# Routing's match: one comparison per pick with a scalar per partition, in place of one over three picks

**Profiler page.** One profiled execution on the slowest core, in us unless ns is written; L12 is line 12 of the kernel. 1 busy time (PEld: TensorE's weight loads), 2 busy tenths in 40 slices (PEclk: granted clock), 3 DMA queues, 4 the chain that ended last, 5 costly groups with the idle time before them and its releaser, 6 DMA issues.

```text
span 1222.4 us, 19174 instructions
## 1 busy us (share of the span) xinstructions
PE 1099.2 (90%) x6013; PEld 821.4 (67%) x6013; DVE 553.9 (45%) x1137; ACT 421.2 (34%) x832; POOL 380.6 (31%) x421
## 2 busy tenths in 40 slices
PE   7999899998999999999399988998688798988984
PEld 4888744888998878887244543444567687777773
DVE  4988766764445446676872501333112211111114
ACT  1566544321112226563244432332223242222220
POOL 0221100000120010101154434542666646666650
PEclk8999999998999999999599999999888999999998
DMA  7000130005980029002055588998788865444438
GB/s 207 2 0 0 36 136 1 1 1 167 349 272 9 0 78 377 18 1 73 13 183 197 190 200 289 352 364 269 241 258 272 274 196 182 137 133 145 138 108 279
DMA packets 97506, 187.89 MB, mean 154 GB/s; under 512 B 14109, under 2 KB 40719, under 8 KB 97436
## 3 DMA queue, kind: packets, MB, share of 16 engines
q1 hardware_dynamic: 69442, 109.45, 25.8%
q0 software_dynamic: 23696, 73.69, 20.0%
q10 hardware_dynamic: 4298, 3.81, 1.0%
HBM read 133.56 MB, written 55.44 MB: 155 GB/s over the span
## 4 chain that ended last, share of the span: by engine, by line
PE 35%; DMA 5%; issue 5%; DVE 3%; another core or an unknown queue 2%; SPq 1%; ACT 1%; POOL 0%; POOLq 0%; ACTq 0%; DVEq 0%
PE f_psY L2073 16%; PE f_psH L2030 14%; PE f_psV L2056 4%; DMA p_d<-shared 2%; SPq L2327 1%; DMA W<-in_f_W1T 1%; PE f_psT L2018 1%; DMA W<-p_d 1%; DVE W L1648 1%; DVE f_xTk L2252 0%; DMA W<-in_f_W2T 0%; ACT shared L2125 0%; DVE W L1643 0%; DMA W<-p_d,f_rows 0%
## 5 line engine op out<-in xcount | busy, mean ns | idle before, releaser
L2073 PE MATMUL f_psY<-W,a_W 128*128 x944 | 245.5, 407 | 51.4 <-issue 28.0
L2073 PEld LDWEIGHTS f_psY<-W,a_W 128*128 128x128 f32 x944 | 182.6, 204 | 80.9 <-issue 58.2
L2030 PE MATMUL f_psH<-W,f_xTk 128*128 x472 | 214.8, 596 | 8.3 <-issue 4.1
L2030 PEld LDWEIGHTS f_psH<-W,f_xTk 128*128 128x128 f32 x472 | 84.1, 190 | 97.8 <-issue 97.3
L2130 ACT ACTIVATE a_W<-f_psV 128x512 f32<-128x512 f32 x118 | 70.1, 598 | 154.0 <-PE f_psV L2056 73.3
L2125 ACT ACTIVATE shared<-f_psH 128x512 f32<-128x512 f32 x118 | 70.5, 598 | 144.6 <-PE f_psH L2030 100.9
L1684 POOL DMA_INDIRECT W<-p_d,f_rows x96 | 93.9, 978 | 67.5 <-issue 25.3
L1684 POOL DMA_INDIRECT shared<-h_d,f_half_toks x90 | 87.8, 976 | 85.2 <-PE f_psV L2056 29.5
L2230 DVE TENSOR_SCALAR a_W<-W,f_wt 128x512 f32<-128x512 f32 x32 | 16.2, 506 | 207.6 <-DMA W<-p_d,f_rows 93.8
L1684 POOL DMA_INDIRECT a_W<-xn_d,f_toks x59 | 57.7, 978 | 90.8 <-PE f_psT L2018 54.2
L2252 DVE TENSOR_TENSOR f_xTk<-f_psY,f_xTk 128x256 f32<-128x256 f32 x52 | 21.7, 424 | 140.5 <-PE f_psY L2073 104.5
(11 more groups left out here) (296 smaller groups left out, 1870.9 us busy)
## 6 DMA issues: line engine op xcount, KB each, us to landing
p_d<-shared SPq DMA_DIRECT2D x118, 256.0 KB
W<-in_f_W1T SPq DMA_DIRECT2D x24, 512.0 KB, 9.2
W<-in_f_W2T SPq DMA_DIRECT2D x24, 512.0 KB
m_wg<-in_m_Wg SPq DMA_DIRECT2D x16, 512.0 KB, 4.1
m_wu<-in_m_Wu SPq DMA_DIRECT2D x16, 512.0 KB, 5.3
m_wd<-in_m_Wd SPq DMA_DIRECT2D x16, 512.0 KB, 6.1
h_d<-a_W SPq DMA_DIRECT2D x32, 256.0 KB
W<-p_d SPq DMA_DIRECT2D x16, 384.0 KB, 9.4
```

The costliest lines, as they stand in the source:

```text
L2030: mm = pe.matmul(psH[:, n % 2, :], xTk[:, i, k, :], W1[c][:, e, k, :], start=k == 0, stop=k == KD - 1)
L2073: mm = pe.matmul(psY[:, n % 2, 0:D], hT[:, m % 2, k, :], W2[c][:, e, k, :], start=k == 0 and not (whole and c == 1), stop=k == KQ - 1 and ...
```

**Old kernel.**

- median of three runs: 1224.21 us
- the profiled execution: time / span: 1224.27 us / 1222.4 us
- busy: PE, DVE, ACT, POOL: 1099.2, 553.9, 421.2, 380.6 us
- chain that ended last, shares: PE 35%, DMA 5%, issue 5%, DVE 3%
- of it at L1648 / L1643 (the two comparisons): 1% / 0%
- L1648: count, mean: 32, 550 ns
- L1643: count, mean: 32, 341 ns
- 593.4 to 610.0 us: PE, DVE, ACT busy; granted clock: 8.61, 15.53, 7.11 us; 0.50
- 668.0 to 692.0 us: PE, DVE, ACT busy; granted clock: 24.00, 15.25, 9.77 us; 1.00

**Reference program.**

```python
def _route_dense(z, k, tau):                      # z: tokens x 12 experts, k = 3
    topi = jax.lax.top_k(z, k)[1]
    topv = jnp.take_along_axis(z, topi, axis=1)
    w = jax.nn.softmax(topv / (tau + EPS), axis=1)
    ...
def _apply_mixture(x, dw, W):
    for e in range(W.shape[0]):
        y = y + x @ W[e].T * dw[:, e:e + 1]
dw1 = _route_dense(x_addr @ U1.T, K, TAU)
dw2 = _route_dense(x_addr @ U2.T, K, TAU)
dw3 = _route_dense(x_addr @ U3.T, K, TAU)
h = _apply_mixture(x_flat, dw1, W1)
h = jax.nn.gelu(h, approximate=False)
y = _apply_mixture(h, dw2, W2)
y = y + dw3 @ b2
```

**Modification.** Each comparison over three picks becomes three `tensor_scalar` comparisons, one for each pick. The row of numbers is read from an fp16 copy, `iota_h`, which GpSimd writes once; the value compared with is an fp32 scalar per partition. Both lists use the two functions.

```diff
+                iota_h = sb(st, "f_iota_h", [P, P], F16)
...
                 def match_tile(dve, i, at_used):
 
                     wait(dve, at_used, i - AR + 1)
-                    return dve.tensor_tensor(
-                        at_hit[:, i % AR], iota[:, 0:LTE].unsqueeze(1).to_broadcast([P, TOP, LTE]),
-                        pdiv[:, :, i:i + 1].to_broadcast([P, TOP, LTE]), ALU.is_equal)
+                    for k in range(TOP):
+                        ins = dve.tensor_scalar(at_hit[:, i % AR, k, :], iota_h[:, 0:LTE], pdiv[:, k, i:i + 1], None, ALU.is_equal)
+                    return ins
 
                 def match_row(dve, i):
-                    return dve.tensor_tensor(
-                        at_row[:, i % AR], iota[:, :].unsqueeze(1).to_broadcast([P, TOP, P]),
-                        pmod[:, :, i:i + 1].to_broadcast([P, TOP, P]), ALU.is_equal)
+                    for k in range(TOP):
+                        ins = dve.tensor_scalar(at_row[:, i % AR, k, :], iota_h[:, :], pmod[:, k, i:i + 1], None, ALU.is_equal)
+                    return ins
...
                         lists(dve, one, psN)
+                        dve.wait_ge(consts, 3)
                         for i in range(TT):
                             match_tile(dve, i, r_at_used).then_inc(hit_ready, 1)
                             match_row(dve, i).then_inc(row_ready, 1)
...
                         pool.tensor_copy(below_b[:, :], below).then_inc(consts, 1)
+                        pool.tensor_copy(iota_h[:, :], iota[:, :]).then_inc(consts, 1)
```

**Effect.** Run time stayed within half a per cent, up by 0.33%.

The changed kernel takes 1229.78 us (median of 42 runs, 1226.24 to 1234.87), the kernel before, in the same sessions, 1225.75 us (median of 42, 1220.06 to 1234.97). The ratio is 1.0033, 95% interval 1.0023 to 1.0043: 4 us slower, between 2.8 and 5.3.

A forecast was written before the change was run, and what follows sets the result against it. VectorE's comparisons were taken to bound the first list: a tile about 1.16 us in place of 0.72, sixteen tiles adding about 7 us, the second list nothing, giving 1231 us, between 1225.5 and 1237; slower by over 0.3% 79%.

The forecast's parts named there:

- What bounds the kernel there: First token list: VectorE's comparisons set the pace, 0.72 us a tile, 11.6 us for sixteen; nothing after starts before it.
- The second list costs nothing: Second token list: comparisons wait behind TensorE, so extra VectorE work is free while below about 0.7 us a tile.
- The cost of one instruction: Both lists, six comparisons a tile: short 0.16 to 0.19 us, long 0.19 to 0.22 us, mostly fixed cost.
- The 14 normalizations: VectorE instructions of 256 elements with two scalars, 0.33 us each back to back, read as fitting about 0.19 us fixed.
- That the comparison might get no fast mode: First list: if is_equal gets no fast mode, a tile takes 1.5 us and the kernel ends near 1237 us.
- The way to a faster kernel: First list: scalar's load overlaps the instruction before, 0.07 us plus a quarter nanosecond an element, 0.56 us a tile, 1221.5 us.

**Why the prediction was right in direction and cause, and too high in size.**

**What bounds the kernel there: right.** The prediction said that VectorE sets the pace of the first list and that everything behind waits for it. With the comparisons of that list made twice, the list grew by 18.0 us over the kernel before, and the kernel by a ratio of 1.0146 (1.0123 to 1.0170), some 17.8 us with 15.0 to 20.8 in the interval. The main cause of the measured loss is this: in the first list six instructions hold VectorE for 0.93 us a tile where two held it for 0.73, sixteen tiles lengthen the list from 12.19 to 15.37 us, and the kernel with the new comparisons in that list alone was slower by a ratio of 1.0028 (1.0015 to 1.0041), about 3.4 us.

**The second list costs nothing: right.** The prediction had VectorE waiting for TensorE there, with up to about 0.7 us a tile to spare. VectorE idled 0.69 us a tile and now idles 0.49, while TensorE's step stayed at 2.10 us. With the new comparisons in the second list alone the ratio was 0.9983 (0.9969 to 0.9996) on one chip and 1.0008 (0.9993 to 1.0022) on another.

**The cost of one instruction: the term that was mis-sized.** The prediction said 0.16 to 0.19 us for the short comparison, 0.19 to 0.22 us for the long one, and so about 1.16 us a tile and 7 us in all; measured are 0.146 and 0.163 us, 0.93 us a tile, 3.2 us in all. It rested on one row, the 180-wide fp16 multiply that holds VectorE for 0.22 us. That row can be split in two ways, 0.13 us fixed with half a nanosecond an element, or 0.17 us fixed with a quarter. The first fits what was measured of the comparisons: with fp32 numbers they follow 0.13 us plus 0.52 ns an element, which gives 0.22 us for 180; the multiply itself was not run at a second size. The new comparisons have the same fixed part but the better rate, a quarter of a nanosecond, a pairing that neither reading held. The 14 normalizations at 0.33 us each, taken as support for a fixed part near 0.19 us, carry two scalars per partition and not one.

The Trainium skill, in VectorE: DVE Perf Modes, section "The perf-mode tier table (the rule you actually need)", has an operation with one tensor and a scalar at four times the base rate for bf16 data in SBUF, twice for fp32, and one with two fp32 tensors at the base rate. The traces agree, with fp16 in the place of bf16: 0.25, 0.52 and about 1 ns an element.

**How near the number came: in part luck.** The forecast of 1231 us lies 1.2 us above the measured 1229.78, but the forecast loss of 7 us lies 3 us above the measured 4. The forecast started from the first median of the kernel before, 1224.21 us, and the comparison at the end from 1225.75. The ratio of 1.0033 is also only just over the 0.3% that the prediction took as its line; the interval, from 1.0023, reaches below it.

**That the comparison might get no fast mode (1.5 us a tile, 1237 us): no.** It got the fastest of the three rates seen.

**The way to a faster kernel (the scalar's load hidden behind the instruction before, 0.07 us fixed, 1221.5 us): no.** The fixed part with a scalar per partition was 0.13 us in both types, in rows of instructions that waited for nothing. The elements did come at a quarter of a nanosecond, as that rival had it, but three fixed parts of 0.13 us cost more than the faster elements gave back.

The Trainium skill, in VectorE: DVE Perf Modes, section "The TRN2 errata — SBUF-src ops pay a fixed extra latency per instruction", states 58 cycles plus the elements over the speed-up for an operation in SBUF. At its 0.96 GHz that is an estimate of 0.076 and 0.094 us for the short and the long comparison, little more than half of the measured distance between starts, while for the wide ones its 0.25 and 0.46 us agree with 0.26 and 0.47.

**Where the rest of the 4 us lies.** The first list accounts for 3.2 us, inside the 2.8 to 5.3 of the measured ratio. The profiled executions differ by 7.0 us in span, and there the list is only a part: it starts 2.5 us earlier after the change, and the time from the first product to the end is 609.7 us before and 616.1 after. But over all eight traces this stretch runs from 604.5 to 616.1 us without regard to what was changed (604.5 with the first list changed alone, 611.8 with its comparisons made twice, 609.8 and 604.7 in two runs of one and the same kernel). That is scatter of the stages behind, whose source was not looked for, and it is larger than the loss, so no single pair of traces shows the loss. Whether 0.8 us of the difference has a cause of its own stays open; the intervals cannot tell it from nothing.

**What to carry to other kernels.**

Before a wide VectorE instruction is split to reach a faster mode, count the fixed parts: here one comparison of two fp32 tensors cost 0.07 us plus 1 ns an element, and three with a scalar per partition in fp16 cost 0.39 us plus 0.25 ns an element. By these numbers the two would meet between 400 and 430 elements in all, an estimate that no run tried, so 384 was about even (0.49 against 0.47 us) and 180 lost (0.44 against 0.26 us). A row that gives one size of an instruction does not split into fixed and growing part; look for two sizes of the same form and type, or give the sum for both splits.

**What the runs showed of the hardware that was not expected.**

The fixed part of a comparison with a scalar per partition was 0.13 us an instruction, with fp16 and with fp32 numbers alike, against 0.07 us for the comparison of two tensors. With 60 elements an instruction, nine tenths of its time (0.13 of 0.146 us) is that fixed part. That it belongs to the scalar per partition, and not to every TENSOR_SCALAR, two instructions just ahead of the first list speak for. They are of the same kind, but the value they work with is a constant in the instruction (a shift by 7, an AND with 127). Timeline of VectorE in the kernel before:

```profile
592.73 0.19 DVE L1626 TENSOR_SCALAR f_part<-f_pki 128x48 int32<-128x48 int32 x1
592.83 0.18 DVE L1627 TENSOR_SCALAR f_part<-f_pki 128x48 int32<-128x48 int32 x1
```

The first holds VectorE for 0.10 us with 48 elements and all, less than the fixed part of the comparisons alone. Type and operation differ too, and no run changed the operand by itself, so this is an indication and no proof.

And an fp16 instruction does not always get the fastest rate: if the 180-wide multiply (fp16 in and out, one scalar) has the same 0.13 us, its 0.22 us leave 0.5 ns an element, where the comparisons of 60 and 128 elements took 0.25. It writes three separated rows of 60 where they write one unbroken row, and it multiplies where they compare; which of these is the reason was not tried.
